# Loading the first context by partition halves on two queues, with six warming products in place of eight

### What is the reference?

```python
def _L0_xattn_ref(teacher_logits, teacher_features, Wq, bq, Wk, bk):
    query = jnp.einsum('bnc,dc->bnd', teacher_features, Wq) + bq     # features: context
    key = jnp.einsum('bnc,dc->bnd', teacher_features, Wk) + bk
    energy = jnp.einsum('bnd,bmd->bnm', query, key)
    attention = jax.nn.softmax(energy, axis=-1)
    x_m = jnp.einsum('bln,bmn->blm', teacher_logits, attention)      # logits: layernorm(x)
    return x_m
...
x = x + _L0_xattn_ref(_layernorm(x), ctx_1024, Wq, bq, Wk, bk)
x = x + _L0_ffn_ref(_layernorm(x), gate_w, up_w, down_w, gate_scale, up_scale, down_scale)
```

### What was edited?

Part 0 and part 1 of context 0 are each cut in two by partitions. ScalarE's queue loads the lower 64 partitions of both parts, and nothing else; SyncE's queue loads the query weights, the upper 64 partitions of both parts, then the key weights, and goes on with the constants as before. The first projection waits for two landings of each part (32 in place of 16). The warming products go from eight to six.

```diff
-WARM_UP = 8
+WARM_UP = 6
...
             sp.dma_start(wT[:, 0:CT, :], wqk[0]).then_inc(wT_landed[0], 16)
-            load_ctx(0, 1)
+            for k in range(CT):
+                sp.dma_start(ctxT[P // 2:P, k, :], ctx_cols[0, P // 2:P, k, :]).then_inc(ctx_landed[0][k], 16)
+            sp.dma_start(wT[:, CT:2 * CT, :], wqk[1]).then_inc(wT_landed[1], 16)
             sp.dma_start(consts[:], cols).then_inc(consts_landed, 16)
             load_ctx(1, 0)
             load_ctx(1, 1)
...
-            act.dma_start(ctxT[:, 0, :], ctx_cols[0, :, 0, :]).then_inc(ctx_landed[0][0], 16)
-            act.dma_start(wT[:, CT:2 * CT, :], wqk[1]).then_inc(wT_landed[1], 16)
+            for k in range(CT):
+                act.dma_start(ctxT[0:P // 2, k, :], ctx_cols[0, 0:P // 2, k, :]).then_inc(ctx_landed[0][k], 16)
...
-                        pe.wait_ge(ctx_landed[b][k], 16)
+                        pe.wait_ge(ctx_landed[b][k], 16 if b else 32)
```

### What does the profiler show before the change?

The page is one execution under the profiler, slowest core; times in us unless marked ns, Lnnn a source line. Parts: engine busy times, 40 slices in busy tenths (PEclk is TensorE's granted clock), DMA queues, the critical chain, the costliest instruction groups (busy, mean ns, idle before and its releaser), DMA issues.

```text
span 347.3 us, 4310 instructions
## 1 busy us (share of the span) xinstructions
PE 342.2 (99%) x1425; PEld 159.3 (46%) x1425; DVE 215.2 (62%) x342; ACT 179.3 (52%) x270; POOL 132.1 (38%) x94
## 2 busy tenths in 40 slices
PE   8999999999999999999999999999999999999995
PEld 6454545445444444444444444444444444444442
DVE  0799897897968887646556546663663453243246
ACT  3578785696646763434467455445823423422230
POOL 1075643641000100205069825624993029980001
PEclk9999999999999999999999999999999999999998
DMA  7999795923701002200000230000013002520003
GB/s 261 426 416 410 283 417 203 359 70 76 221 16 53 0 0 62 59 0 0 0 3 0 47 75 0 1 0 0 0 38 83 2 0 80 192 91 0 2 0 121
DMA packets 17869, 35.30 MB, mean 102 GB/s; under 512 B 2112, under 2 KB 10560, under 8 KB 16064
## 3 DMA queue, kind: packets, MB, share of 16 engines
q1 hardware_dynamic: 17568, 34.76, 28.0%
q10 hardware_dynamic: 288, 0.39, 0.3%
HBM read 26.75 MB, written 4.19 MB: 89 GB/s over the span
## 4 chain that ended last, share of the span: by engine, by line
PE 94%; DVE 5%; issue 0%; DVEq 0%
PE bank L948 24%; PE bank L949 24%; PE bank L904 13%; PE bank L958 11%; PE bank L957 11%; PE bank L871 4%; PE bank L881 4%; PE bank L890 2%; PE bank L911 1%; DVE attnT L677 1%; DVE attnT L672 1%; DVE ctxT L481 1%; DVE part L402 1%; DVE x_all L474 1%; DVE magic L431 0%; DVE up_q L446 0%
## 5 line engine op out<-in xcount | busy, mean ns | idle before, releaser
L596 DVE SCALAR_TENSOR_TENSOR attn<-bank,scales,attn 128x512 f32<-128x512 f32 x48 | 36.0, 750 | 77.6 <-PE bank L949 75.0
L948 PE MATMUL bank<-hT_hi,gate_q 128*128 128x512 f16 x192 | 72.8, 379 | 0.0
L949 PE MATMUL bank<-hT_lo,gate_q 128*128 128x512 f16 x192 | 72.8, 379 | 0.0
L948 PE MATMUL bank<-hT_hi,up_q 128*128 128x512 f16 x192 | 72.8, 379 | 0.0
L949 PE MATMUL bank<-hT_lo,up_q 128*128 128x512 f16 x192 | 72.8, 379 | 0.0
L814 ACT ACTIVATE f_hi<-attn 128x512 f16<-128x512 f32 x46 | 29.0, 630 | 81.1 <-DVE attn L596 81.1
L957 PE MATMUL bank<-down_q,f_hi 128*128 (+1 forms) x184 | 69.7, 379 | 0.0
L958 PE MATMUL bank<-down_q,f_lo 128*128 (+1 forms) x184 | 69.7, 379 | 0.0
L601 DVE TENSOR_TENSOR f_lo<-attn,f_hi 128x512 f16<-128x512 f32 x46 | 44.2, 961 | 29.9 <-ACT f_hi L814 29.9
L904 PE MATMUL bank<-attnT,xT 128*128 128x512 f32 x128 | 56.5, 593 | 0.1
L811 ACT ACTIVATE attn<-bank,scales 128x512 f32<-128x512 f32 x48 | 32.7, 680 | 43.7 <-PE bank L949 43.7
(11 more groups left out here) (88 smaller groups left out, 387.0 us busy)
## 6 DMA issues: line engine op xcount, KB each, us to landing
raw<-in_w_all SPq DMA_DIRECT2D x18, 512.0 KB, 7.8
column<-in_w_cols SPq DMA_DIRECT2D x6, 1024.0 KB, 10.5
x_all<-in_x_rows SPq DMA_DIRECT2D x4, 1024.0 KB, 11.9
xT<-in_x_cols SPq DMA_DIRECT2D x4, 1024.0 KB, 8.0
ctxT<-ctxT SPq DMA_DIRECT2D x64, 64.0 KB, 2.0
out_x<-x_all SPq DMA_DIRECT2D x12, 256.0 KB, 2.0
ctxT<-in_ctx_cols SPq DMA_DIRECT2D x7, 256.0 KB, 5.6
out_x<-attnT SPq DMA_DIRECT2D x4, 256.0 KB, 2.0
```

The source lines that it names most:

```text
L596: nc.vector.scalar_tensor_tensor(fused[:, q, :], gu_bank[q][1][:], col(scales, j * 2 + (IT + q)), silu[:, q, :], ALU.mult, ALU.mult).then_ ...
L948: mm(dst[:], lhsT, hT_hi[:, (b % 2) * KT + k, :], start=(k == 0), stop=False)
L949: t = mm(dst[:], lhsT, hT_lo[:, (b % 2) * KT + k, :], start=False, stop=(k == KT - 1))
```

### How fast was the old version?

| | |
|---|---|
| time, median of 3 runs | 349.24 us (349.1 to 349.29) |
| profiled execution | 349.07 us, its span 347.3 us |
| TensorE busy | 342.2 us (99% of the span) |
| VectorE, ScalarE, GpSimd busy | 62%, 52%, 38% |
| chain that ended last, whole span | TensorE 94%, VectorE 5% |
| chain, 0 to 40 us | TensorE from 1.03 us on |

### Did it help?

The changed kernel takes 351.87 us (median of 7, 350.28 to 352.14) against 349.29 us (348.99 to 350.09) for the kernel before, 2.58 us or 0.7% more. The profiled execution took 351.88 us, its span is 350.1 us, 2.8 us longer than before; the one profiled before (349.07 us) is among the fastest of its kernel, so the two traces lie a little further apart than the medians. No run in this study was disturbed, and yet single times of one kernel lie up to 3 us apart; why is part of the answer.

The account below looks back on a forecast made before the run. TensorE, busy 99% of the span, was taken to bound the kernel. Gains of 0.15 + 0.2 = 0.35 us, taken as 0.25 since part may return as waits, gave 349.0 us, range 348.4 to 350.3.

Parts of the forecast that it names:

- Two of the eight products fewer free TensorE: Warming before the first projection: six products end at about 3.85 us, the clock rises at about 4.05, projection starts perhaps 0.15 earlier.
- the strongest way to lose: TensorE idle at about 3.85 us, before the rise: about 3 us more at half speed cost 1.5 us, 350.7 us.
- I leave it at 4.3: Landing of context 0's first part: same bytes ahead of it in the new order, so still at 4.3 us.
- That 0.2 us goes: First projections: with key weights behind both parts, part 1 lands about 0.3 us earlier, ending a 0.2 us loss.
- A shift passes nearly one for one: First 40 us: the chain is TensorE alone, so a shift of the first projection reaches the end nearly whole.
- the 0.35 us that were forecast: Sum of the gains at the start: 0.15 us earlier first projection plus 0.2 us less waiting; taken as 0.25 us.

### Why was the prediction wrong?

**Outcome.** The prediction was 349.0 us, a small gain; the kernel took 351.87 us. The main cause is that TensorE falls idle between six warming products and late data, and its clock then rises from the lower to the higher of its two levels (1.2 and 2.4 GHz) only during the fifth microsecond of the projections. In the changed kernel the idle stretch runs from 3.96 to 4.96 us, the clock rises at 9.67 us, and the twelve records of the first three projections take 7.72 us in place of 5.35: 2.37 of the 2.82 us by which the two traces differ. With the two products put back and the rest of the change kept, the kernel took 350.35 us beside 350.03 for the kernel before (recorded ratio 1.0017, against 1.0053 for the whole change).

**"Two of the eight products fewer free TensorE" at no cost in the likeliest case: the step that failed.** It took the time of the rise from one trace, about 4.05 us, and saw only 0.2 us between the end of six products and that time. The rise is not at a fixed time. By the record of the granted clock in each trace, it came at 4.06, 5.80 and 5.92 us in three kernels with eight products and no long idle stretch, at 5.79 us with six products begun later and no idleness, and at 8.46, 9.67 and 10.22 us in three executions with six products and then 0.66, 1.00 and 1.23 us of idleness. (A fourth kernel with eight products, and a pause of about 0.25 us among them, had it at 7.23 us.) Eight products last until about 4.5 to 4.8 us and join the projections or nearly so; six leave it to chance. Of 27 executions with six products begun at 1.03 us, 16 took more than 351.1 us; of 87 with eight, 2 did. None of the 11 shorter ones was traced, so what decides between the two outcomes within one kernel stays open. The Trainium skill, "TensorE: Matmul & The Clock Gate", Part 1 (the HAM clock gate), says that the clock goes by recent activity and not by a count of matmuls, and that the time of the rise differs between runs of one kernel. The trace agrees: with six products and no idleness the clock came up at 5.79 us, with six and 1.00 us of idleness at 9.67.

**Named as the strongest way to lose, but mis-sized.** Idleness before the rise was the stated danger, at 1.5 us and 350.7 us. It is worth more: five records that start 0.85 to 0.99 us apart in place of 0.43, and a sixth in part, 2.37 us in all. It was also rated as the exception, though by their times six products met it in 16 of the 27 executions: the loading of the kernel before with six products gave five times of 349.1 to 350.04 us and five of 351.15 to 352.24. That the late landing adds to this is not shown (five of ten slow with the old loading, 11 of 17 with the new).

**"I leave it at 4.3": wrong.** Part 0 was expected to land when it did before, because the same bytes lie ahead of it. Its upper half landed at 4.83 us, and the start moved 0.45 us back instead of 0.15 forward. Bandwidth is not what held it. The windows of the changed kernel, 2.4 to 3.6 us (SyncE, columns: stretch, length, granted clock, DMA share, GB/s):

```profile
2.40:2.60 0.20, 1.00 0.77 277
2.60:2.80 0.20, 1.00 1.09 113
2.80:3.00 0.20, 1.00 0.16 10
3.00:3.20 0.20, 1.00 0.22 31
3.20:3.40 0.20, 1.00 0.62 174
3.40:3.60 0.20, 1.00 0.96 297
```

The transfers ran dry at 2.8 us, while on each queue its half of part 0 had been issued by 1.8 us. In the kernel before the rate was 369 to 415 GB/s from 2.8 to 4.2 us. The issues themselves took longer: two halves 1.21 us, where one whole part took 0.42 us. With both parts loaded whole, the key weights behind them and eight products, the kernel took 349.96 us, against 350.35 with the halves: by the medians the halves cost about 0.4 us (the intervals of the two ratios overlap a little), the move of the key weights nothing. What made the queue run dry was not found.

**"That 0.2 us goes": there was hardly anything to gain.** Moving the key weights behind both parts was to take away 0.2 us of waiting for part 1, a figure read from twelve records that take 5.39 us against 12 x 0.43 = 5.16. But the 5.39 us run to the end of the last record, which overlaps the next product. That next product starts here:

```profile
9.70 3.60 PE L881 MATMUL bank<-kT,qT 128*128 128x512 f32 x8
```

From start to start the twelve take 9.70 - 4.47 = 5.23 us, so 0.07 us is lost, although a weight load sat idle for 0.53 us. In the new loading with eight products the twelve records took 5.74 us, because the first was slow.

**"A shift passes nearly one for one": right for the loss; a gain would have met another wait.** The loss passed on whole: 2.83 us at the energies, 2.8 us at the end. For a gain, ScalarE counts: it squares blocks of weight columns as they land, and then copies out of PSUM the transposed attention that TensorE's next product needs. In the kernel before, from 32 to 46 us:

```profile
35.97 1.91 ACT L707 ACTIVATE column<-column 128x2048 f32<-128x2048 f32 x1 [0.92 <-DMA column<-in_w_cols]
37.79 0.19 ACT L707 ACTIVATION_READ_ACCUMULATOR column<-column 128x1 f32 x1
37.88 2.04 ACT L718 ACTIVATE attnT<-bank 128x512 f32<-128x512 f32 x4
```

and in the changed kernel:

```profile
37.77 1.91 ACT L710 ACTIVATE column<-column 128x2048 f32<-128x2048 f32 x1
39.59 0.19 ACT L710 ACTIVATION_READ_ACCUMULATOR column<-column 128x1 f32 x1
40.66 2.06 ACT L721 ACTIVATE attnT<-bank 128x512 f32<-128x512 f32 x4 [0.89 <-PE bank L893]
```

Where ScalarE waits for TensorE, in the changed kernel, the copies begin 0.47 us after the first transposition (chain: 33.32 + 6.87 = 40.19 us; 40.66). In the kernel before the transpositions begin at 37.36 us, so the copies could have begun at 37.83 and did at 37.88, right behind a square that had waited 0.92 us for its transfer. An earlier TensorE alone would not have made them earlier. TensorE itself still had room there. With six products begun later it did wait for the first copy, and went on 2.64 us after the square began (38.05 and 40.69 us). By that, an estimate, it could have gone on at 35.97 + 2.64 = 38.61 us in the kernel before, where it did at 39.10: some 0.5 us of room, enough for the 0.35 us that were forecast.

With the key weights moved the room was gone, because the square's load came later. With the halves and eight products, and with whole parts and eight products, the square began so:

```profile
37.27 1.92 ACT L710 ACTIVATE column<-column 128x2048 f32<-128x2048 f32 x1 [1.27 <-DMA column<-in_w_cols]
37.63 1.92 ACT L709 ACTIVATE column<-column 128x2048 f32<-128x2048 f32 x1 [1.54 <-DMA column<-in_w_cols]
```

By the same 2.64 us TensorE could not go on before 39.91 and 40.27 us, later than the 39.10 of the kernel before, however early the projections began, as long as that load came when it did. With six products begun later this showed: TensorE waited 0.8 us, and of 2.1 us won at the start against the changed kernel 1.0 us was left. Why the load came later is not shown; in the old loading with a pause among the eight products the square also began late, at 37.02 us.

### What carries over to other kernels?

In this kernel warming products served to leave no idle stretch before the real work, not to reach a number: size them by the latest landing of the first operands, with a margin, and count the case that the clock rises later than in the one trace at hand. Take several times of such a kernel and look whether they split, since here a split of 2 us went with a clock that rose late in the three long executions that were traced. And before pricing a gain at the start, look on the other engines for the next wait that a gain would run into, and for how much room is left before it.

### What did the runs show that was not expected?

- The granted clock in the windows stands at 1.00 from 4 to 10 us of the changed kernel, although products there start 0.85 us apart in place of 0.43. The clock record of that trace has no entry before 9.67 us, and the column shows 1.00 where there is none. At the start of a kernel the lengths of the records tell the level; that column does not.
- Idleness of 0.66 to 1.23 us behind 2.9 us of products went with a rise 3.8 to 5.0 us after the work resumed (8.46 - 4.63; 10.22 - 5.20), no sooner than from a fresh start (4.06 - 1.03 = 3.0 us in the kernel before, 5.79 - 2.04 = 3.8 us with six products begun later, 5.92 - 1.03 = 4.9 us with whole parts and eight products).
- Halving a load by partitions made each issue longer (0.6 in place of 0.42 us on SyncE) and part 0 complete later (4.83 us, in place of 4.31 in the kernel before and 4.7 with whole parts and the key weights moved).
